# Attention in quarters of 256 queries by two key blocks, ten steps a unit, each step beginning with a score tile

### What is the reference?

```python
q, k = _rotary(q, x), _rotary(k, x)
qn, kn = _layernorm(q, ln_g, ln_b), _layernorm(k, ln_g, ln_b)
scores = jnp.einsum('bhqd,bhkd->bhqk', qn, kn) / jnp.sqrt(hd)
scores = jnp.where(causal, scores, jnp.finfo(scores.dtype).min)
w = jax.nn.softmax(scores, axis=-1)
a = jnp.einsum('bhqk,bhkd->bhqd', w, v)
```

### Which lines change?

The 12 blocks of 512 queries by 128 keys become 10 blocks of 256 queries by two key blocks of 128, each with two matmuls a head for the shifted scores and two sets of matmuls in each weighing. The score tiles of a unit become 18 instead of 24, all 512 columns wide and partly made of two pieces; eight steps hold two of them and two steps one. A step begins with a score tile, the second comes between the shifted scores, and transposes go between the two weighings. psB gets three banks; psO and psL share one bank as psOL, which ScalarE alone copies out, four times a unit. `whole` is doubled, VectorE's `low` comes a step later, the cut covers two squares a head, and the steps in which sums are inverted are moved.

```diff
--- before.py
+++ after.py
@@ -580,16 +580,26 @@
     NG = B * GROUPS
     HALF = TB // 2
     W = HALF * P
+    QW = 2 * P
+    NQ = C // QW
     ROWS = 3 * HD
     NR = ROWS + 2
 
-    ITEMS = [(p, t, n) for p in range(2) for t in range(TB) for n in range(t // HALF + 1)]
-    BLOCKS = [(half, kb) for half in range(2) for kb in range((half + 1) * HALF)]
+    PIECES = [[(4, 0, 4)], [(5, 0, 4)], [(1, 0, 2), (5, 4, 6)], [(0, 0, 1), (2, 0, 3)], [(6, 0, 4)],
+              [(4, 4, 5), (6, 4, 7)], [(3, 0, 4)], [(7, 0, 4)], [(7, 4, 8)]]
+    ITEMS = [(p, pieces) for p in range(2) for pieces in PIECES]
+    BLOCKS = [(q, g) for q in range(NQ) for g in range(q + 1)]
     NI, NW = len(ITEMS), len(BLOCKS)
-    assert NI == 2 * NW
+    SINGLE = (2, 4)
+    assert NI == 2 * NW - len(SINGLE)
     SHIFT_LAG = NW + 2
     BUFS = 3
     PROBS = 3
+    BANKS = 3
+
+    def items_of(w):
+        start = 2 * w - sum(1 for x in SINGLE if x < w)
+        return range(start, start + (1 if w in SINGLE else 2))
 
     def unit(k):
         return k // NW, k % NW
@@ -613,7 +623,7 @@
     def weigh_at(k):
         return shift_at(k - 1)
 
-    DIAGONAL = [w for w, (half, kb) in enumerate(BLOCKS) if kb >= half * HALF]
+    DIAGONAL = [w for w, (q, g) in enumerate(BLOCKS) if g == q]
 
     def cut_at(k):
         at = shift_at(k)
@@ -621,14 +631,14 @@
 
     def take_at(k):
         at = shift_at(k - 2)
-        return (at[0], BLOCKS[at[1]][0]) if at and BLOCKS[at[1]][1] == (BLOCKS[at[1]][0] + 1) * HALF - 1 else None
+        return (at[0], BLOCKS[at[1]][0]) if at and at[1] in DIAGONAL else None
 
     STEPS = range(-NW, NG * NW + SHIFT_LAG + NW + 6)
 
     turns = []
     for k in STEPS:
         if score_at(k):
-            turns += [("score", NI * score_at(k)[0] + 2 * score_at(k)[1] + i) for i in range(2)]
+            turns += [("score", NI * score_at(k)[0] + i) for i in items_of(score_at(k)[1])]
         if prep_at(k):
             turns.append(("prep", 2 * prep_at(k)[0] + prep_at(k)[1]))
         if peaks_at(k) is not None:
@@ -649,28 +659,27 @@
         ones = sb("b_ones", [P, HD])
         land = sb("b_land", [P, 2, TB, P])
         v = sb("b_v", [P, 2, TB, P])
-        whole = sb("b_whole", [P, C])
+        whole = sb("b_whole", [P, 2, C])
         halves = sb("b_halves", [P, 4, C], F32R)
         ln = sb("b_ln", [P, 2])
         ln_q = sb("b_ln_q", [P, 2])
         stack = sb("b_stack", [P, BUFS, 2, 4, C], F32R)
         top = sb("b_top", [P, 2, 2, 4 * TB])
         corner = sb("b_corner", [P, 2, 4 * TB])
-        masked = sb("b_masked", [P, 4, P])
+        masked = sb("b_masked", [P, 2, 2, 2, P])
         least = sb("b_least", [P, 4 * TB])
         peaks = sb("b_peaks", [P, P])
         peak_rows = sb("b_peak_rows", [8 * TB, P])
         probT = sb("b_probT", [P, PROBS, 4, W])
-        sums = sb("b_sums", [P, 2, C])
+        acc = sb("b_acc", [P, 2, 2, C])
         few = sb("b_few", [P, 2, C // HD])
-        att = sb("b_att", [P, 2, C])
         psA = ctx.enter_context(nc.psum_tensor("b_psA", [P, 2, 2, W], F32))
-        psB = ctx.enter_context(nc.psum_tensor("b_psB", [P, 2, W], F32))
-        psO = ctx.enter_context(nc.psum_tensor("b_psO", [P, W], F32))
-        psL = ctx.enter_context(nc.psum_tensor("b_psL", [P, W], F32))
+        psB = ctx.enter_context(nc.psum_tensor("b_psB", [P, BANKS, W], F32))
+        psOL = ctx.enter_context(nc.psum_tensor("b_psOL", [P, 2, QW], F32))
+        att, sums = acc[:, 0], acc[:, 1]
 
         names = ("mask_in ln_ready whole ident_ready consts k_ones qk_in v_in turned hi_done lo_done scored maxed peaks_ready "
-                 "peaks_turned peaks_copied peaks_in shifted expd cut weighed summed taken_o taken_l sums_out few_in inverted few_out "
+                 "peaks_turned peaks_copied peaks_in shifted expd cut weighed summed taken sums_out few_in inverted few_out "
                  "wide_in scaled end_inverted end_scaled").split()
         s = {n: sem("b_" + n) for n in names}
         stack_in = [sem(f"b_stack_in{j}") for j in range(4)]
@@ -727,7 +736,7 @@
                 sp.dma_start(dst, att[:, n % 2].rearrange("p (t q) -> p t q", q=P)).then_inc(stored, 16)
 
             def sums_out(n):
-                sp.wait_ge(s["taken_l"], 2 * n + 2)
+                sp.wait_ge(s["taken"], NQ * (n + 1))
                 sp.dma_start(scratch["sums"][0], sums[0:P:HD, n % 2]).then_inc(s["sums_out"], 16)
 
             def few_in(n):
@@ -754,8 +763,8 @@
                     lay_peaks(peaks_at(k))
                 if w == 4 and n + 2 < NG:
                     load(n + 2)
-                if 0 <= n - 2 < NG - 1 and w in (4, 5, 8, 9):
-                    {4: sums_out, 5: few_in, 8: few_out, 9: wide_in}[w](n - 2)
+                if 0 <= n - 2 < NG - 1 and w in (3, 4, 6, 8):
+                    {3: sums_out, 4: few_in, 6: few_out, 8: wide_in}[w](n - 2)
                 if 4 <= w < 8 and n + 1 < NG:
                     lay_stacks(n + 1, w - 4)
                 if w == 7 and 0 <= n < NG:
@@ -778,17 +787,17 @@
                 if m == 0:
                     for j in range(4):
                         at_least(pool, stack_in[j], 48 * n)
-                pool.tensor_scalar(halves[:, 3 if m else 0], whole[:], 1.0, 1.0, ALU.mult, ALU.mult).then_inc(s["hi_done"], 1)
+                pool.tensor_scalar(halves[:, 3 if m else 0], whole[:, m], 1.0, 1.0, ALU.mult, ALU.mult).then_inc(s["hi_done"], 1)
 
             def cut(n, w):
                 pool.wait_ge(s["expd"], 4 * (NW * n + w) + 4)
-                square = probT[:, (NW * n + w) % PROBS, :, 0:P]
-                pool.affine_select(out=square, in_=square, compare_op=ALU.is_ge, fill=0.0, base=0,
-                                   pattern=[[0, 4], [1, P]], channel_multiplier=-1).then_inc(s["cut"], 1)
+                squares = probT[:, (NW * n + w) % PROBS].rearrange("p j (e c) -> p j e c", c=QW)[:, :, :, 0:P]
+                pool.affine_select(out=squares, in_=squares, compare_op=ALU.is_ge, fill=0.0, base=0,
+                                   pattern=[[0, 4], [0, 2], [1, P]], channel_multiplier=-1).then_inc(s["cut"], 1)
 
             def normalise(n):
                 pool.wait_ge(s["wide_in"], 64 * n + 64)
-                pool.wait_ge(s["taken_o"], 2 * n + 2)
+                pool.wait_ge(s["taken"], NQ * (n + 1))
                 for half in range(2):
                     cols = slice(half * W, (half + 1) * W)
                     mul = pool.tensor_tensor(att[:, n % 2, cols], att[:, n % 2, cols], sums[:, n % 2, cols], ALU.mult)
@@ -800,8 +809,8 @@
                 if prep_at(k):
                     high(*prep_at(k))
                 n, w = unit(k)
-                if w == 10 and 0 <= n - 2 < NG - 1:
-                    normalise(n - 2)
+                if w == 0 and 0 <= n - 3 < NG - 1:
+                    normalise(n - 3)
 
         @block.tensor
         def _(pe):
@@ -817,19 +826,20 @@
                 mm.then_inc(s["turned"], 1)
 
             def score(n, i):
-                p, t, m = ITEMS[i]
+                p, pieces = ITEMS[i]
                 if n == 0 and i == 0:
                     pe.wait_ge(s["consts"], 4)
-                if t == 0:
+                if i % len(PIECES) == 0:
                     for j in (2 * p, 2 * p + 1):
                         pe.wait_ge(stack_in[j], 48 * n + 48)
                 slot_free(pe, "score", NI * n + i)
                 out = slot("score", NI * n + i)
-                lo, hi = m * W, min((m + 1) * W, (t + 1) * P)
                 for h in range(2):
-                    j = 2 * p + h
-                    mm = pe.matmul(out[:, h, 0:hi - lo], stack[0:ROWS, n % BUFS, 1, j, t * P:(t + 1) * P],
-                                   stack[0:ROWS, n % BUFS, 0, j, lo:hi], start=True, stop=True)
+                    j, col = 2 * p + h, 0
+                    for t, lo, hi in pieces:
+                        mm = pe.matmul(out[:, h, col:col + (hi - lo) * P], stack[0:ROWS, n % BUFS, 1, j, t * P:(t + 1) * P],
+                                       stack[0:ROWS, n % BUFS, 0, j, lo * P:hi * P], start=True, stop=True, skip_group_check=True)
+                        col += (hi - lo) * P
                 mm.then_inc(s["scored"], 1)
 
             def turn_peaks(n):
@@ -838,20 +848,24 @@
                 pe.transpose(slot("peaks", n)[:, 0, 0:P], peaks[:], ident[:]).then_inc(s["peaks_turned"], 1)
 
             def shift(n, w, j):
-                half, kb = BLOCKS[w]
+                q, g = BLOCKS[w]
                 i = 4 * (NW * n + w) + j
                 if w == 0 and j == 0:
                     pe.wait_ge(s["peaks_in"], 32 * n + 32)
                     pe.wait_ge(s["k_ones"], 1 + BUFS)
-                at_least(pe, s["expd"], i - 1)
-                first = max(kb, half * HALF)
-                cols = slice(0, (half + 1) * W - first * P)
-                mm = pe.matmul(psB[:, i % 2, cols], stack[0:NR, n % BUFS, 0, j, kb * P:(kb + 1) * P],
```

(126 more changed lines are left out.)

### What does the profiler show before the change?

One profiled execution on the slowest core, in us unless ns is written; L12 is line 12 of the kernel. 1 busy time (PEld: TensorE's weight loads), 2 busy tenths in 40 slices (PEclk: granted clock), 3 DMA queues, 4 the chain that ended last, 5 costly groups with the idle time before them and its releaser, 6 DMA issues. The chain is left out here.

```text
span 2423.7 us, 31792 instructions
## 1 busy us (share of the span) xinstructions
PE 2211.0 (91%) x11496; PEld 1588.9 (66%) x11496; DVE 1207.5 (50%) x2775; ACT 790.4 (33%) x1671; POOL 755.8 (31%) x732
## 2 busy tenths in 40 slices
PE   6999993699899999999578799999999999999998
PEld 3777772454554554554266588888888888888887
DVE  5999995566666666665289412212122222222212
ACT  3333331155555555555345311111111111111111
POOL 2666775012212212212276122222222222222221
PEclk8999997599999999999899899999999999999999
DMA  6222223555465465452388411211121212121111
GB/s 226 70 87 104 104 87 111 121 130 134 107 151 132 108 154 128 107 137 68 84 273 298 157 32 52 70 53 65 53 70 48 70 53 70 48 66 35 53 53 52
DMA packets 164833, 243.66 MB, mean 101 GB/s; under 512 B 20605, under 2 KB 87293, under 8 KB 164185
## 3 DMA queue, kind: packets, MB, share of 16 engines
q1 hardware_dynamic: 160504, 229.27, 32.8%
q0 software_dynamic: 3136, 9.46, 1.4%
q10 hardware_dynamic: 1056, 3.15, 0.3%
HBM read 131.69 MB, written 59.26 MB: 79 GB/s over the span
## 5 line engine op out<-in xcount | busy, mean ns | idle before, releaser
L1353 DVE TENSOR_TENSOR f_gu<-f_psU,f_silu 128x512 f32<-128x512 f32 x128 | 88.6, 692 | 712.6 <-PE f_psU L1420 712.6
L990 ACT ACTIVATE b_probT<-b_psB 128x512 f32<-128x512 f32 (+3 forms) x768 | 336.0, 490 | 280.5 <-PE b_psB L849 274.7
L920 DVE TENSOR_REDUCE b_top<-b_psA 128x2 f32<-128x1024 f32 (+2 forms) x320 | 287.8, 902 | 121.5 <-PE b_psA L831 121.3
L1309 POOL TENSOR_SCALAR f_wd_hi<-f_wd 128x512 fp32r<-128x512 f32 x128 | 83.4, 652 | 820.0 <-PE f_psD L1405 776.3
L849 PE MATMUL b_psB<-b_stack 98*128 98x512 f32 (+3 forms) x768 | 253.8, 397 | 6.8 <-ACT b_probT L990 6.8
L849 PEld LDWEIGHTS b_psB<-b_stack 98*128 98x128 f32 x768 | 131.1, 189 | 171.1 <-issue 106.5
L1329 ACT ACTIVATE f_silu<-f_psG 128x512 f32<-128x512 f32 x128 | 76.7, 599 | 504.5 <-PE f_psG L1420 504.5
L786 POOL TENSOR_SCALAR_AFFINE_SELECT b_probT<-b_probT 128x512 f32<-128x512 f32 x128 | 81.1, 634 | 486.6 <-ACT b_probT L990 486.6
L831 PE MATMUL b_psA<-b_stack 96*128 96x512 f32 (+3 forms) x768 | 191.9, 370 | 43.0 <-DVE b_top L920 20.9
L1418 PE MATMUL f_psG<-f_hT_hi,w_hi 128*128 128x512 f32 x512 | 200.4, 391 | 11.2 <-DVE f_hT_lo L1347 11.2
L1419 PE MATMUL f_psG<-f_hT_hi,w_lo 128*128 128x512 f32 x512 | 200.1, 391 | 0.0
(11 more groups left out here) (173 smaller groups left out, 3985.3 us busy)
## 6 DMA issues: line engine op xcount, KB each, us to landing
b_stack<-b_halves SPq DMA_DIRECT2D x192, 256.0 KB, 4.9
f_wd<-in_wd_t SPq DMA_DIRECT2D x128, 256.0 KB, 2.7
qkv_d<-a_t SPq DMA_DIRECT2D x32, 512.0 KB, 2.7
b_land<-qkv_d SPq DMA_DIRECT2D x32, 512.0 KB, 4.3
a_x<-in_x SPq DMA_DIRECT2D x32, 256.0 KB, 3.3
qkv_d<-a_v SPq DMA_DIRECT2D x32, 256.0 KB, 3.0
b_v<-qkv_d SPq DMA_DIRECT2D x16, 512.0 KB, 5.8
att_d<-b_att SPq DMA_DIRECT2D x16, 512.0 KB, 3.4
```

The source lines that it names most:

```text
L920: last = dve.tensor_reduce(into, tile[:, :, 0:width], AX.X, ALU.max, negate=True)
L990: act.activation(probT[:, (NW * n + w) % PROBS, j, 0:width], psB[:, i % 2, 0:width], ACT.Exp).then_inc(s["expd"], 1)
```

### What were the times without the change?

| what | value |
|---|---|
| time, median of 3 runs (lowest to highest) | 2425.92 us (2419.62 to 2426.41) |
| the profiled execution's own time | 2425.46 us |
| span of the profiled execution | 2423.7 us |
| TensorE matmul busy | 2211.0 us (91%) |
| VectorE busy | 1207.5 us (50%) |
| ScalarE busy | 790.4 us (33%) |
| POOL busy | 755.8 us (31%) |
| a unit of attention, by the timeline (from one 256-column pair of shifted scores at 803.81 us to that of the next unit at 848.44 us) | 44.63 us |
| ScalarE in the same stage: widening a transposed 128x1024 tile; copying 128x512 of sums out (means) | 1205 ns; 605 ns |
| attention stage, by the timeline | about 445 to 1190 us |

### What was expected?

TensorE was taken to bound the kernel. Steps and transposes summed to 39.7 us, plus 1.6 for ScalarE: 41.3 us a unit, 3.3 less, times 16.5 about 55 us saved, so 2370 us, range 2340 to 2402.

### What happened to the run time?

New time over old: 0.9665, so faster.

| | time, median (lowest to highest) | ratio to before, 95% interval |
|---|---|---|
| before | 2423.52 us (2419.62 to 2426.41) | |
| changed kernel | 2342.48 us (2339.75 to 2343.86) | 0.9665 [0.9652, 0.9679] |

A forecast was written before the change was run, and what follows sets the result against it.

The forecast's parts named there:

- TensorE bounds the stage: Where the change acts, TensorE is busy 93.6 of 100 us at full clock, VectorE 64, ScalarE 53.
- a unit's period is what counts: Sixteen attention units overlap, so the change moves a unit's period times a little over 16; 3.3 us less a unit.
- a full step would take 3.96 us: Six of a unit's ten steps were put at 3.96 us each, the other four at 3.52.
- The half-width matmuls: Weighings in two 256-column halves cost some 0.07 us a step more; more 128-column shifted scores about 0.05 us each.
- the strongest way to the other side: Unhidden weight loads and single-tile steps stalling on ScalarE: 45.5 us a unit, kernel 2440 us; slower by over 0.3%: 0.07.
- What goes is waiting: Columns stay equal; in a step, 0.3 to 0.4 us is the fourth shifted score waiting for the second exponential.
- the third bank of psB takes most of it away: A third psB bank removes most of the 0.3 to 0.4 us a step that shifted scores wait.
- The period of before: One unit of the kernel before was taken as 44.6 us by the table.
- The 1.6 us a unit allowed for ScalarE's delays: In steps with a transpose or a take, ScalarE's 1.20 and 0.61 us delay the exponentials; 1.6 us added.
- the sum of 39.7 us: A new unit: six steps at 3.96, four at 3.52, less 0.86 for single-tile steps, plus 2.7 for transposes.

### Why was the prediction right in direction and size but for the wrong share of causes?

The measured outcome: 2423.5 to 2342.5 us, 81 us less, inside the range of 2340 to 2402 but near its end; 55 us less, 2370, was forecast.

The main cause is that TensorE, which bounds the attention, waits less: a unit of the sixteen takes 40.43 us where it took 45.44 in the mean. Idle time is 2.6 us a unit of this, from 31.6 to 3.2 us in 500 us of attention. The rest lies in what counts as busy: shifted scores that were stretched by the wait for a bank of psB, and stretches in which the clock of TensorE had fallen. Idle time alone does not tell the gain: with nothing but the transposes moved between the weighings it fell from 31.6 to 21.5 us in the same 500 us, and the kernel took 2423.95 us, as before. Taken apart by runs that take one step after the other (medians, from runs beside the kernel before, which took 2424.5 us in the first set and 2425.3 in the second):

| from the kernel before to the changed one | time | step |
|---|---|---|
| before | 2424.5 us | |
| transposes between the weighings, low halves a step later, POOL's scaling at step 0 | 2386.8 | -38 |
| quarters by two key blocks, ten steps, full tiles, one bank for both sums, and all else in the diff but the next two rows | 2355.3 | -32 |
| third bank of psB | 2337.0 | -18 |
| each step begins with a score tile | 2342.5 | +5.5 |

- That TensorE bounds the stage, and that a unit's period is what counts: right. 5.01 us a unit times 16 is 80 us, the whole gain. The forecast called its clock full; over the 100 us that were read the granted clock was 0.98, with 0.66 in the 5 us from 890 us.
- That a full step would take 3.96 us: right, it took 3.97. The half-width matmuls cost as little as estimated: four shifted scores of 256 columns take 0.48 us, 0.12 each. So the strongest way to the other side, weight loads that don't hide behind 256 columns, did not come.
- "What goes is waiting": right. That the third bank of psB takes most of it away: this is the step that failed. With both score tiles between the pairs of shifted scores, as before, going from three banks back to two cost the changed kernel 18 us of the 81. The wait for a bank fell by more than that, since the full tiles cover it too. In the unit of before from 803.81 us the last two shifted scores of seven steps take 0.13 to 0.34 us longer than without a wait, 1.9 us in all; in the changed kernel's unit from 801.85 us it is 0.5 us, in two steps. By the waits of the weight loads it is 2.8 us a unit and 0.6. So as an estimate this wait is 22 to 35 us of the 81.
- The largest step of the table, 38 us, was had in the kernel before by moving three things that the forecast gave no term. In the kernel before VectorE stood 5.5 us a unit in its queue until POOL had made the high halves, and TensorE waited for the score slots that VectorE empties; with the three moves VectorE's wait is gone and TensorE's idle time in the 500 us is 7.8 us. With the transposes and the low halves moved but POOL's scaling left in place the kernel took 2446.96 us, 60 us more than with all three: there the scaling, 2.5 us long, stood ahead of the cut of a diagonal block in POOL's queue, and the weighing waited 2.36 us for the cut. The scaling was not moved alone, so how the 38 us divide among the three, and whether the low halves had to move, stays open.
- That the time fell inside the range all the same is in part luck. The new unit was added up from steps without any wait for a score slot and set against a measured unit that held such waits, so they dropped out of the difference without being named.
- The period of before was taken from the one unit in the timeline that was looked at, 44.63 us. It was the shortest of thirteen, counted from the second of each unit's two transposes of q and k to the next unit's; the mean was 45.44. This term was 0.8 us a unit too small, 13 us in all. Two things lengthen units. One is TensorE's wait for a slot ahead of the transpose of the maxima (L838), 0.17 to 1.77 us: in the eight of the thirteen units that ran at full clock, the length less this wait is 44.46 to 44.48 us each time. In these eight the wait grows, but for one pair of neighbours, as POOL's scaling, which starts when its data lands, starts later, from 28.3 to 30.0 us after the start of a unit so counted (L816), and so meets the operations on the maxima. The other is the clock: the other five units are 1.0 to 2.0 us longer than 44.47 us and their wait. Over all thirteen the two are 0.5 us a unit each. The rows of before, POOL and VectorE (start us, us, engine, line, operation, idle before):

```profile
966.34 2.52 POOL L794 TENSOR_TENSOR b_att<-b_att,b_sums 128x512 f32<-128x512 f32 x2 [3.03 <-DMA b_sums<-sums_d]
...
967.70 1.21 DVE L928 SCALAR_TENSOR_TENSOR b_least<-b_corner,b_least 128x32 f32<-128x32 f32 x1
...
970.64 0.30 PE L838 MATMUL b_psA<-b_ident,b_peaks 128*128 128x128 f32 x1 [1.77 <-DVE b_corner L917]
```

In these rows L928, an operation on 128x32 elements, takes 1.21 us, against 0.19 us at 832.46 us, and the transpose of the maxima waits 1.77 us for the slot.

- The 1.6 us a unit allowed for ScalarE's delays were too many. Measured against the sum of 39.7 us, 0.7 us are left in all, so this term was 0.9 us a unit too large. The two mis-sized terms together, 1.7 us a unit or 27 us, are the 26 us between 55 and 81.
- That each step begins with a score tile, so that one tile and not two stands between the pairs of shifted scores, had no term. It costs 5.5 us with three banks and 51 us with two (2355.3 against 2406.4), so the third bank is mostly there to pay for that order: a single tile of 0.48 us between the pairs does not give ScalarE, at 0.57 us a head, the time to free a bank; two tiles nearly do. The same cover fits the 32 us of the smaller blocks: with tiles of 512 columns throughout, the score matmuls of most steps cover the exponentials, where tiles from 128 to 512 columns left a wait behind the narrow ones. In full steps of before the scores took 0.64, 0.70 and 0.82 us and the last shifted scores 0.90, 0.84 and 0.71, by the starts in the timeline: 1.53 or 1.54 each time. Across this step, with two banks on either side, the waits of the weight loads for a bank fell from 2.7 to 1.0 us a unit, so the cover is at most 1.6 of the 1.8 us that a unit became shorter. How the 32 us divide between it, the fewer steps and the shared bank was not tried apart.

### What carries over to other kernels?

Before a wait is named as the cause, read all that end on the bounding engine in one whole period, and follow each back through the queues of the others: a late slot may come from an operation that stands in order behind a third engine. Take the period from many repetitions, since the one in view may be the shortest. An extra buffer and the order of the work that it covers have one price together (the third bank is worth 18 us with two score tiles between the shifted scores and 64 us with one), and so have an early position in a queue and what stands behind it: of three moves that save 38 us together, the transposes alone gained nothing and the two without POOL's scaling lost 22 us. The scaling alone should have been tried as well.

### What did the runs show of the hardware?

The clock of TensorE fell in the kernel before though no wait near it was long. There, waits of 0.65 and 0.83 us in one step are followed by transposes and a weighing at half the clock, the lower of its two levels (1.2 and 2.4 GHz), 1.92 and 1.87 us where 1.09 and 1.06 are usual:

```profile
888.47 0.97 PE L831 MATMUL b_psA<-b_stack 96*128 96x512 f32 x4 [0.65 <-DVE b_top L920]
...
890.62 1.92 PE L816 MATMUL b_psA<-b_ident,b_land 128*128 128x128 f32 x8 [0.83 <-DVE b_top L920]
892.46 1.87 PE L868 MATMUL b_psO<-b_probT,b_v 128*32 128x512 f32 x8
```

The granted clock of the 5 us from 890 us is 0.66. There are three more such falls between 520 and 990 us, and the four units that hold one are 1.0 to 1.2 us longer than the others once their other waits are taken off, 4.4 us together. Waits of the same 0.65 and 0.83 us stand at that place in every unit, and in nine of thirteen the clock stayed full, so they alone do not bring the fall about; what tips it is not shown. The changed kernel and the one with the three moves alone run at full clock throughout from 490 us to the end of the attention's matmuls, and their units are equal within 0.1 us. The Trainium skill (TensorE: Matmul & The Clock Gate, "What's actually happening") has the clock set by how busy TensorE has been; the traces agree: within the attention's steady part the clock fell only in the kernel before and in the two variants of it that left POOL's scaling in place (with the transposes moved, and with transposes and low halves moved), and these three have the most idle time of TensorE, 21.5 to 31.6 us in 500 against 7.8 or less in the others.

VectorE's L928, which has two inputs in SBUF, ended at 968.91 us, 0.05 us after POOL's second multiplication ended (966.34 and 2.52 us). The Trainium skill (SBUF — State Buffer, "SBUF: two separate sides") says that a VectorE operation with two SBUF inputs and a GpSimd operation that reads SBUF lock each other out for a whole instruction; this pair of rows agrees with it.
